# A two-layer local-attention network behind a long convolution: taps summed on TensorE, a quadrant mask, and 21 constant products

### What does this kernel compute?

```python
def _L0_attn_ref(x, delta, alpha, beta, gamma, omega):        # x: 16 x 512 x 128
    p, a = sigmoid(delta), sigmoid(alpha)                      # 128 channels x 16 states
    q = 1.0 - p * a
    kernel = p * beta * exp(t * log(q))                        # q ** t, t = 0..511
    k = einsum('dnl,dn->dl', kernel, gamma * scale)            # the taps: 128 x 512, summed over 16 states
    out = irfft(rfft(x, 1024) * rfft(k, 1024))[:512]           # causal convolution along the sequence
    return out + x * omega

def _layer(x, wqkv, qs, ksc, wo, lg, lb, w1, b1, w2, b2):      # twice
    q, k, v = split(shift_token(x) @ wqkv)
    q, k = rotary_xpos(l2norm(q) * qs, l2norm(k) * ksc)
    sim = where((i < j) | (i > j + WINDOW) | (j == -1), -big, q @ k.T)   # window of 64, one block back
    x = x + (softmax(sim) @ v) @ wo
    h = layernorm(shift_token(x)) * lg + lb
    a, g = split(h @ w1 + b1)
    return x + (a * gelu(g)) @ w2 + b2

x = x + _L0_attn_ref(layernorm(x), ...)
z = layernorm(x)
return x + layers(z)
```

### Which lines change?

The taps of 128 channels x 16 states are laid out as 8 channels x 16 states on the partitions and 16 groups of channels beside each other. VectorE now grows only the first 128 powers of each state (7 doublings) and works out the start value of each of the four tiles. TensorE multiplies the powers by the start values, spread so that one product also sums over the states: 16 products write all four tiles of the taps, transposed, into one bank, with one more for `omega`. The VectorE sums, the ScalarE doublings and the four transposes are gone. `kernel_spectrum` and `conv_before` (its result kept in a buffer `carry`) run in the prologue ahead of `add_span(0)`, `conv_own` stays in the first slot and adds the buffer. The feed-forward gain is applied to the transposed activations rather than to `w1`, so that the copies of `w1` no longer wait for `shift_bias`. The biases are shifted with 2 instructions and not 12. The mask of the scores is added by four products of 64 rows and 64 columns of weights and not by two of 128 columns. `keep_warm` issues constant products, whose results nobody reads, at four places: 4, 3, 6 and 8 of them. Three small loads change their place or shape.

```diff
 RUNS = ((1, 113), (113, P))
@@ -56,15 +55,14 @@
 SP_ORDER = [("shift_in", 0), ("store", 8), ("mlp_in", 5), ("shift_v", 2)]
-PE_ORDER = [("values", 4), ("mlp_up", 6), ("score", 2), ("transpose_out", 4), ("transpose_in", 0), ("conv_back", 1),
+PE_ORDER = [("values", 4), ("mlp_up", 6), ("score", 2), ("transpose_out", 4), ("transpose_in", 0), ("hold_clock", 0), ("conv_back", 1),
             ("transpose_p", 3), ("project_qk", 0), ("project_out", 4), ("project_v", 0), ("mlp_down", 6),
             ("transpose_qk", 1), ("mlp_transpose", 5)]
 ACT_ORDER = [("softmax_exp", 3), ("copy_v", 1), ("square", 1), ("mlp_high", 6), ("copy_qkt", 2), ("mlp_gelu", 6),
              ("input_high", 0), ("copy_out", 4), ("copy_p_low", 3)]
 DVE_ORDER = [("rotate_q", 3), ("mlp_mean", 8), ("add_attention", 7), ("conv_mean", 4), ("rotate_k", 3),
              ("mlp_add", 9), ("mlp_low", 8), ("sum_squares", 3), ("normalise_out", 6), ("mlp_hidden", 8),
-             ("maxima", 4), ("conv_own", 0), ("input_low", 2), ("conv_add", 3), ("mlp_stats", 7), ("copy_p_high", 5),
-             ("conv_kernel", 0), ("conv_before", 2)]
+             ("maxima", 4), ("conv_own", 0), ("input_low", 2), ("conv_add", 3), ("mlp_stats", 7), ("copy_p_high", 5)]
 POOL_ORDER = [("scale_k", 1), ("mlp_rstd", 5), ("norm_z", 1), ("mlp_norm", 5), ("add_q", 0), ("add_k", 0),
...
-DVE_GROWS = 8
+DOUBLINGS = 7
+GROUPS = 16
+LANES = P // STATES
 PAIR_ORDER = (0, 2, 1, 3)
 Z_READY = {r: 2 * i + k + 1 for i, pair in enumerate(PAIR_ORDER) for k, r in enumerate((2 * pair, 2 * pair + 1))}
 WARM = 7
+WARM_BACK, WARM_BIAS, WARM_SHIFT, WARM_FIRST = 4, 3, 6, 8
 def build_program(nc, T):
...
-            def transpose_taps(tile):
-
-                if tile == 0:
-                    pe.wait_ge(ident_in, 16)
-                need(pe, summed, tile + 1)
-                need(pe, taps_copied, min(tile, 2))
-                nc.tensor.transpose(p_small[:, tile * P:(tile + 1) * P], kernel_taps[:, tile * P:(tile + 1) * P],
-                                    ident[:, :]).then_inc(taps_mm, 1)
+            def sum_taps():
+
+                pe.wait_ge(ident_in, 16)
+                pe.wait_ge(pick_in, 16 * 2)
+                nc.tensor.matmul(p_small[:, 0:D], ident[0:1, :], omega[0:1, :], start=True, stop=False, skip_group_check=True)
+                need(pe, grown, DOUBLINGS + 1)
+                pe.wait_ge(spread_done, 1)
+                sums = p_small[:, :].rearrange("p (t d) -> p t d", t=FTILES)
+                for g in range(GROUPS):
+                    last = nc.tensor.matmul(sums[:, :, g * LANES:(g + 1) * LANES], powers[:, g, :], spread[:, g, :, :],
+                                            start=False, stop=(g == GROUPS - 1), skip_group_check=True)
+                last.then_inc(taps_mm, 1)
             def transform_taps(tile):
-                need(pe, taps_copied, tile + 1)
+                need(pe, taps_copied, 1)
                 span, a = divmod(tile, 2)
                 for f in range(FTILES):
                     last = nc.tensor.matmul(p_qk[:, span * 512 + f * P:span * 512 + (f + 1) * P], wave[:, a, f, :], tapsT[:, tile, :],
@@ -390,6 +401,15 @@
                     pe.wait_ge(hid_done, HT * issued["mlp_up"] - HT + 1)
+            def keep_warm(count, bank):
+                for k in range(count):
+                    nc.tensor.matmul(bank[0:2 * HEADS, 0:2 * P], minus_half[:, :], minus_half[:, 0:1].broadcast_to([P, 2 * P]),
+                                     start=True, stop=True)
+
+            def hold_clock(m, b, l, r):
+                if m == 0:
+                    keep_warm(WARM_FIRST, p_qk)
+
...
             def transpose_qk(m, b, l, r):
                 if m == 0:
-                    need(pe, combined, 3)
+                    need(pe, carried, 1)
                 t_read()
                 need(pe, q_added, m + 1)
                 for t in range(PAIRS):
@@ -471,14 +491,15 @@
                 need(pe, qkt_copied, m + 1)
                 need(pe, exp_done, m)
                 if m == 0:
-                    need(pe, combined, 2)
+                    need(pe, image_done, 1)
                     pe.wait_ge(pad_done, N_PAD)
                     pe.wait_ge(mask_in, 16 * 2)
-                rows = ROWS if b == 0 else WINDOW
                 for a in range(2):
-                    nc.tensor.matmul(p_s[:, a * 512:(a + 1) * 512], mask_q[0:rows, :],
-                                     band[0:rows, :].unsqueeze(1).broadcast_to([rows, PAIRS, P]),
-                                     start=True, stop=False, skip_group_check=True)
+                    half = slice(a * DH, (a + 1) * DH)
+                    for v in range(2):
+                        nc.tensor.matmul(p_s[v * WINDOW:(v + 1) * WINDOW, a * 512:(a + 1) * 512], mask_q[half, :],
+                                         band[half, 1 if b == 0 and v == 0 else 0, :].unsqueeze(1).broadcast_to([DH, PAIRS, P]),
+                                         start=True, stop=False, skip_group_check=True)
                 for p in range(PAIRS):
                     for v in range(2):
                         key = (2 * b + v) * WINDOW
@@ -564,7 +585,7 @@
...
-                nc.tensor.matmul(p_qk[0:2 * HEADS, 0:2 * P], minus_half[:, :], minus_half[:, 0:1].broadcast_to([P, 2 * P]),
-                                 start=True, stop=True)
+            keep_warm(WARM, p_qk)
             transform_y(0)
-            for tile in range(2):
-                transpose_taps(tile)
+            sum_taps()
+            for tile in range(FTILES):
                 transform_taps(tile)
             transform_y(1)
+            keep_warm(WARM_BACK, p_small)
             transform_back(0)
-            for tile in range(2, 4):
-                transpose_taps(tile)
-            for tile in range(2, 4):
-                transform_taps(tile)
+            need(pe, spec_copied, SPANS)
+            keep_warm(WARM_BIAS, p_qk)
             shift_bias()
             issued["shift_bias"] += 1
+            keep_warm(WARM_SHIFT, p_qk)
             steps = {name: counted(name) for name in steps}
             for t in range(SLOTS):
                 run_slot(t, PE_ORDER, steps)
@@ -609,41 +628,16 @@
                 act.wait_ge(w_in[l], 16)
                 nc.scalar.activation(wqkv[:, 0, l], wqkv_in[l], ACT.Copy).then_inc(w_hi, 1)
...
-            def copy_taps(tile):
-                need(act, taps_mm, tile + 1 if tile < 2 else FTILES)
-                nc.scalar.activation(tapsT[:, tile, :], p_small[:, tile * P:(tile + 1) * P], ACT.Copy).then_inc(taps_copied, 1)
-
-            def grow_act(j, n):
-                size = 1 << j
-                nc.scalar.activation(taps[:, n, size:2 * size], taps[:, n, 0:size], ACT.Copy,
-                                     scale=powers[:, j, n:n + 1]).then_inc(grown_act, 1)
-
+            def copy_taps():
+                need(act, taps_mm, 1)
+                nc.scalar.activation(tapsT[:, :, :], p_small[:, :].rearrange("p (t d) -> p t d", t=FTILES), ACT.Copy).then_inc(taps_copied, 1)
+
+            def w1_high(l):
+                act.wait_ge(w1_ins, 16 * LAYERS)
+                nc.scalar.activation(w1[:, 0, l, :, 0:HID], w1_in[:, l], ACT.Copy).then_inc(w1_hi, 1)
+
+            copy_taps()
             wqkv_high(0)
-            need(act, grown, 8)
-            need(act, power_done, 7)
-            for n in range(DVE_GROWS, STATES):
-                grow_act(7, n)
-            need(act, grown, 9)
-            need(act, power_done, 8)
-            need(act, grown_act, STATES - DVE_GROWS)
-            for n in range(STATES):
-                grow_act(8, n)
-                if n == 1:
-                    copy_taps(0)
-                if n == 7:
-                    copy_taps(1)
-
-            def w1_high(l):
-                if l == 0:
-                    act.wait_ge(w1_ins, 16 * LAYERS)
-                    act.wait_ge(b_in, 16 * 2)
-                act.wait_ge(lb_mm, 1)
-                nc.scalar.activation(w1_in[:, l], w1_in[:, l], ACT.Copy, scale=lg[:, l:l + 1]).then_inc(w1_gain, 1)
-                act.wait_ge(w1_gain, l + 1)
-                nc.scalar.activation(w1[:, 0, l, :, 0:HID], w1_in[:, l], ACT.Copy).then_inc(w1_hi, 1)
-
-            copy_taps(2)
-            copy_taps(3)
             for l in range(LAYERS):
                 w1_high(l)
             wqkv_high(1)
...
             def mlp_high(j, l, r):
                 need(act, m_tr, j + 1)
                 need(act, up_mm, j * HT)
-                nc.scalar.activation(h2T[:, 0, :], p_small[:, 0:MT], ACT.Copy).then_inc(h2_hi, 1)
+                if j == 0:
+                    act.wait_ge(b_in, 16 * 2)
+                nc.scalar.activation(h2T[:, 0, :], p_small[:, 0:MT], ACT.Copy, scale=lg[:, l:l + 1]).then_inc(h2_hi, 1)
...
-            def grow(j, count):
+            def grow(j):
                 size = 1 << j
                 need(dve, power_done, j)
                 need(dve, grown, j + 1)
```

(179 more changed lines are left out.)

1 line of the change is left out of this document (removed).

### What did one profiled run look like?

One profiled execution on the slowest core, in us unless ns is written; L12 is line 12 of the kernel. 1 busy time (PEld: TensorE's weight loads), 2 busy tenths in 40 slices (PEclk: granted clock), 3 DMA queues, 4 the chain that ended last, 5 costly groups with the idle time before them and its releaser, 6 DMA issues. The chain is left out here.

```text
span 278.6 us, 5930 instructions; the slowest of 8 cores (275.1 to 278.6 us)
## 1 busy us (share of the span) xinstructions
PE 215.0 (77%) x2058; PEld 173.4 (62%) x2058; DVE 192.5 (69%) x408; ACT 157.9 (57%) x339; POOL 156.4 (56%) x157
## 2 busy tenths in 40 slices
PE   8618658278477889889889997987989897887544
PEld 2506448156355667677777776876877686677533
DVE  4695994798655777787688687768777677445322
ACT  2068000602384695596696958759687685874211
POOL 3225904558977666775679379568646946203030
PEclk9775896569867999999999999999999999999959
DMA  5987000000121200200030011012002003000000
GB/s 103 287 220 222 0 0 11 1 0 0 28 48 43 45 1 2 64 10 2 15 83 4 5 36 38 2 36 63 2 7 58 18 9 98 2 11 21 10 19 19
DMA packets 13572, 11.46 MB, mean 41 GB/s; under 512 B 6718, under 2 KB 10728, under 8 KB 13544
## 3 DMA queue, kind: packets, MB, share of 16 engines
q1 hardware_dynamic: 13544, 11.09, 16.1%
HBM read 5.78 MB, written 0.52 MB: 23 GB/s over the span
## 5 line engine op out<-in xcount | busy, mean ns | idle before, releaser
L1105 POOL TENSOR_TENSOR rn<-ss,minus_half 128x16 f32<-128x16 f32 x16 | 46.6, 2910 | 16.2 <-DVE ss L923 15.5
L697 ACT ACTIVATE pS<-p_s,nbias,rn 128x128 f32<-128x128 f32 x128 | 46.4, 473 | 0.1
L334 PE MATMUL p_qk<-wqkv,hT 128*128 128x512 f32 x96 | 29.1, 442 | 11.5 <-DVE hT L891 11.5
L1086 POOL TENSOR_TENSOR qk<-t 128x512 f32<-128x512 f32 x16 | 20.4, 1276 | 24.5 <-DVE t L902 24.5
L334 PEld LDWEIGHTS p_qk<-wqkv,hT 128*128 128x128 f32 x96 | 18.3, 205 | 18.9 <-DVE hT L891 15.6
L927 DVE TENSOR_REDUCE nmax<-p_s 128x8 f32<-128x1024 f32 x16 | 19.6, 1224 | 13.0 <-PE p_s L488 13.0
L508 PE MATMUL p_qk<-Vs,pT 128*64 128x65 f32 x256 | 18.0, 223 | 10.7 <-ACT sq L663 10.7
L921 DVE TENSOR_REDUCE ss<-sq 128x16 f32<-128x1024 f32 x16 | 19.5, 1217 | 9.5 <-ACT sq L663 9.5
L898 DVE TENSOR_TENSOR t<-p_qk,tab 128x512 f32<-128x512 f32 x32 | 21.9, 684 | 5.6 <-PE p_qk L334 5.4
L508 PEld LDWEIGHTS p_qk<-Vs,pT 128*64 128x64 f32 x256 | 16.1, 137 | 13.9 <-issue 13.8
L655 ACT ACTIVATE hT<-p_small 128x128 fp32r<-128x128 f32 x16 | 4.4, 276 | 33.9 <-PE p_small L436 33.9
(11 more groups left out here) (116 smaller groups left out, 542.9 us busy)
## 6 DMA issues: line engine op xcount, KB each, us to landing
Vs<-V SPq DMA_DIRECT2D x28, 130.0 KB, 2.4
t<-in_wqkv_dram SPq DMA_DIRECT2D x1, 768.0 KB, 11.0
hidden<-in_wqkv_dram SPq DMA_DIRECT2D x1, 768.0 KB, 5.6
outs<-in_w_dram SPq DMA_DIRECT2D x2, 341.0 KB, 9.2
x<-in_x_dram SPq DMA_DIRECT2D x4, 128.0 KB, 5.3
wave<-in_wave_dram SPq DMA_DIRECT2D x1, 512.0 KB, 6.3
back<-in_back_dram SPq DMA_DIRECT2D x1, 512.0 KB, 6.4
tab<-in_rope_dram SPq DMA_DIRECT2D x1, 512.0 KB, 12.0
```

Source lines behind the costliest of these rows:

```text
L334: last = nc.tensor.matmul(out, weights(a), moving(b), start=(k == 0), stop=(k == 2))
L697: last = nc.scalar.activation(pS[:, m % 2, j, :], p_s[:, j * P:(j + 1) * P], ACT.Exp, bias=nbias[:, m % 2, j:j + 1], scale=rn[:, m % 2, h: ...
L1086: nc.gpsimd.tensor_tensor(qk[:, m % 2, 0:INNER], t1[:, m % 2, 0:INNER], t2[:, m % 2, 0:INNER], ALU.add).then_inc(q_added, 1)
L1105: nc.gpsimd.tensor_tensor(rn[:, m % 2, :], ss[:, m % 2, :], minus_half[:, :], ALU.pow).then_inc(rn_done, 1)
```

### What were the times without the change?

| | before |
|---|---|
| time, median of 3 runs | 282.62 us (281.33 to 293.18) |
| profiled execution, its own time | 280.45 us |
| span of its slowest core | 278.6 us |
| spans of the 8 cores | 275.1 to 278.6 us |
| mean granted TensorE clock | 0.90 to 0.92 |
| TensorE, VectorE, ScalarE, GpSimd busy | 77%, 69%, 57%, 56% of the span |

### Did it help?

Run time went down by 3.5%.

| | before | after |
|---|---|---|
| time, median of 4 runs | 287.64 us (281.33 to 293.18) | 271.96 us (270.36 to 273.9) |
| ratio of the undisturbed runs | | 0.9648, 95% interval 0.9533 to 0.9763 |
| profiled execution, its own time | 280.45 us | 270.36 us |
| span of its slowest core | 278.6 us | 268.6 us |
| spans of the 8 cores | 275.1 to 278.6 us | 261.7 to 268.6 us |

The account below looks back on a forecast made before the run. VectorE was taken to bound the kernel up to the first rotation at 61.91 us. Savings of 5.2, 2.3, 2.7 and 4, together 14.2 us, gave 268.5 us, range 262.5 to 274.5.

Parts of the forecast that it names:

- The spectrum of the first taps would be copied 5.2 us earlier: First term, in the prologue: small products 4.4 us, copy 0.6, eight products 2.1, so the copy at about 21.6, not 26.81.
- The second pair of reductions goes, and the carried span's product fits in its place: 2.3 us: Second term, on VectorE: the 7.15 us pair goes; the carried span's product and the kernel's tail take some 4.8.
- The stretch up to the first rotation loses the carried span's work: 2.7 us net: Third term, from 55.90 to 61.91 us: 5.9 less, 1.2 back for adding the buffer, 2 for the projection now showing.
- The wait for the bias products goes: 4 us: Fourth term, before the first rotation: the 3.45 us wait and ten of twelve small additions go, 4 us less.
- What the start gains stays in the time: Behind the first rotation: the pipeline starts when VectorE gets there, so the 14.2 us gained was expected to stay.
- The quadrant mask counts as nothing: In the mask of the scores: the four quadrant products were counted as nothing in either direction.
- a risk of 0.4 us more a block: Strongest opposing case: mask 0.4 us more in 16 blocks, projection delayed 7 us, about 282 us; within 2% given 0.06.
- The eight products near the path delay the projection by up to 2 us: Ahead of the first projection: only the last eight of 21 constant products stand near the path, at worst about 2 us.

### Why was the prediction wrong in its sum, though the time lay in its range?

**Main cause.** The kernel went from 282.62 us in the three runs known at first (287.64 with a fourth) to 271.96 us, ratio 0.9648. On cores whose mean granted clock stayed above 0.865, called undisturbed here, the mean span fell by 11.3 us, from 276.0 to 264.7, and two parts share that about evenly. The new prologue alone, without the constant products and with the old mask, brought such cores to 271.1, 4.9 us less. Adding the quadrant mask to it brought 265.7, 5.4 more. The 21 products brought the last 1.0, which is within the scatter. With the line drawn at a clock of 0.90, the prologue gives 6.1, the mask 5.2 and the products nothing, so each share is good to about a microsecond. As the slowest core counts, and cores differ more in clock than before (0.86 to 0.94 in the profiled execution against 0.90 to 0.92), about 10 of the 11.3 us arrived in the profiled span, 278.6 to 268.6.

**The forecast 268.5 us (262.5 to 274.5), a gain of 14.2 us, all from an earlier first rotation.** The time lay in the range and the direction was right; the gain was 10 us and came from other places than the sum had it.

1. *The spectrum of the first taps would be copied 5.2 us earlier.* It was 2.5 (26.81 to 24.32; 3.3 in the mean of eight cores). This term was mis-sized: the small products were priced at 4.4 us and took from 14.52 to 19.86, and the transform of the two tiles that the copy waits for was priced at 2.1, which is one tile; it took 3.8. Each of these products is two instructions in the trace (32 for the sixteen, 16 for the two tiles), and the forecast had counted one. VectorE then waited 8.18 us for TensorE, so that in this stretch TensorE had become the limit. Two reductions of 7.17 us put back into this wait did not move the copy (24.02).
2. *The second pair of reductions goes, and the carried span's product fits in its place: 2.3 us.* Right. From the first image (end 31.31) to the addition at 35.96 it took 4.7 us, against 7.0 before.
3. *The stretch up to the first rotation loses the carried span's work: 2.7 us net.* It lost 0.7: from the second span's product to the rotation 10.96 us before (50.95 to 61.91) and 10.27 after (40.63 to 50.90). The combination and the added buffer took 1.87, 1.75 and 2.17 us, while GpSimd split the weights from 41.49 to 50.01 us. In the kernel before the same three took 0.72, 1.88 and 1.23, so they grew by 2.0 us, which is what the term lacks. The forecast had left them at their old price.
4. *The wait for the bias products goes: 4 us.* Right. From the last normalisation factor to the second span's product it was 4.2 us (46.71 to 50.95) and is 0.1. These four terms come to 9.7 us and not 14.2. Another 1.3 that no term had came from the first image's combination, which ended 8.3 us after the copy of the spectrum before and 7.0 after the change; so the first rotation gained 11.0.
5. ***What the start gains stays in the time.*** This is the step that failed. The first rotation came 11.0 us earlier, the second only 6.6. Before, the first projection ran while VectorE was busy with the convolution, and the second span's back transform began 0.2 us after the first rotation. Now the rotation follows half of the projection at once and the back transform begins 3.4 us after it. TensorE has also waited 3.18 us for the first block's activations and runs at the lower clock level behind it (mean granted clock 0.58 from 49 to 60 us): the back transform takes 5.65 us, not 3.69. The step between the rotations grew from 7.2 to 11.6 us. In the same execution two of the eight cores kept the full clock behind a wait of 3.1 us: their step was 8.4 us and their spans 261.7 and 261.9, against 267.1 to 268.6 for the four with steps of 11.6 to 11.8; the step is 3.2 us of that, and what the rest is stays open. Without any constant products the wait was 6.6 us and the projection took 2.9 us on all eight cores. With six more of them ahead of the projection the clock did not fall to the lower level on any core of the profiled execution, the step was 8.4 to 9.4 us and the undisturbed cores fell to 262.9. So the low clock is the larger part of what was given back (11.6 against 8.4), and the later start of the back transform the rest (8.4 against 7.2). Why the clock fell on four cores and not on two behind the same wait stays open. The new prologue alone, on one undisturbed core against one of the kernel before, had 10.9 us at the first rotation, 6.5 at the second and 7.1 at the end.
6. *The quadrant mask counts as nothing.* Wrong, and this hid the fault of step 5 in the total. Four products on separate quarters of the array ran together in 0.41 us and not two one after the other in 0.60, and with the scores behind them 0.35 us a block was saved. With the old mask put back, undisturbed cores took 5.3 us more, and VectorE's wait for the scores of 16 blocks was 12.6 us on most of them and not 6.8. By itself, on the kernel before, the mask gave 3.6, ratio 0.9878 (0.9804 to 0.9953). The forecast had named the mask as a risk of 0.4 us more a block; it was a gain of nearly that.
7. *The eight products near the path delay the projection by up to 2 us.* They did not: they end at 45.97 us and the projection is released at 49.15. Without all 21 the undisturbed cores took 1.0 us more.

**What stays open.** Pairs of cores run long at a clock of 0.81 in some executions: 9 of 84 pairs for the kernel before (without the cores of its first four executions, two of which took 293 us), 2 of 16 for the changed kernel, 15 of 24 with the prologue alone, 19 of 24 with more constant products, none of 16 with the mask alone. This costs a core some 5 to 10 us and explains why the prologue alone measured slower than the kernel before (284.01 us, ratio 1.0134) though its undisturbed cores gained 4.9. All kernels in which it is frequent have the new prologue, which keeps TensorE busy from 9 to 29 us with few gaps (19.0 to 19.3 of these 20 us in the changed kernel, 17.3 with the prologue alone, 12.7 before). But the busy time does not rank them: with four unread VectorE reductions put into the changed kernel it was 19.3 us, and 13 of 44 pairs were hit. That this density brings it on is a guess and not shown: no run changed it alone, and the changed kernel has only four executions, so that 2 of 16 may be luck.

### What carries over to other kernels?

- Don't measure a prologue's gain at the first instruction of the steady work. Follow it to the second and third block: work that used to hide under the removed work comes out there, and so does a clock that falls in a new wait. Here 11.0 us became 6.6.
- A small piece that every block repeats can weigh as much as a large one at the start: 0.35 us in 16 blocks was worth about as much (5.3 us) as a prologue that reaches the first rotation 11 us earlier (4.9). Price it from its rows before setting it to nothing.
- Constant products that hold TensorE's clock are worth what the work behind them saves on the path, and no more. On eight cores look at every core's clock: the version with the best undisturbed cores (262.9) had a worse time (277.38) than the changed kernel (271.96, in four executions taken apart from it).

### What did the runs show of the hardware?

The granted clock took a third value, 0.81, beside full (1.00, 2.4 GHz) and half (0.50, 1.2 GHz). Windows of the changed kernel's profiled execution, core 5 and then core 0 (busy time by engine, then granted clock, DMA share, GB/s):

```profile
core 5: us, PE busy (x) PEld busy (x) DVE busy (x) ACT busy (x) POOL busy (x), PEclk, DMA share, GB/s
...
29.00:49.00 20.00, 16.48 (x85) 9.30 (x84) 17.85 (x33) 1.17 (x2) 12.37 (x12) 1.00 0.02 3
...
110.00:230.00 120.00, 106.28 (x1293) 90.97 (x1288) 91.34 (x189) 92.16 (x194) 78.53 (x74) 1.00 0.12 28
```
```profile
core 0: us, PE busy (x) PEld busy (x) DVE busy (x) ACT busy (x) POOL busy (x), PEclk, DMA share, GB/s
...
70.00:110.00 40.00, 35.82 (x390) 30.59 (x388) 28.89 (x56) 27.35 (x66) 28.38 (x20) 0.81 0.13 29
110.00:180.00 70.00, 66.99 (x716) 58.31 (x715) 50.83 (x105) 51.12 (x108) 46.92 (x45) 0.81 0.11 25
```

Core 0 is at 0.81 from 36 us on, behind a stretch in which TensorE had been busy almost without a break (19.3 of the 20 us from 9 to 29), lower for a time where TensorE waits more (0.62 in the mean of 60 to 70 us), and returns to 1.00 before 200 us; its span is 268.0 us against 261.7. Core 1 does the same within a microsecond, cores 2 and 3 of the same die do not. Whether the busy stretch brings it on is not shown.

The Trainium skill, "TensorE: Matmul & The Clock Gate", Seeing it yourself, states a peak-current limit that takes a whole die to 13/16 of the clock. The 0.81 agrees; the whole die does not: here the unit was a pair, in the profiled executions and in the clocks of all others, and the measurement decides. That a peak current is the cause here no run shows.

Four quarter products at once (0.41 us for four of 0.40) were more than expected. So was how much GpSimd slows VectorE: an addition of two SBUF operands of 128x512 took 0.69 us alone and, beside GpSimd, anything from 0.92 to 4.12 us in the rows above, while the product that reads one operand from PSUM stayed at 2.46 to 2.48 us for four. The Trainium skill, "GPSIMD Engine Reference", Key points, says that GpSimd shares its SBUF interfaces with VectorE, with contention for instructions with two SBUF inputs; by that rule, and by these rows, the combination and the added buffer are hit and the product is not.
